# Value products of two attentions: probabilities in f32 as the stationary operand, in place of f16 halves as the moving one

**Profile.** How to read it: one execution, slowest core, us unless ns; L and a number is a source line. 1 busy time by engine, 2 the same in 40 slices (tenths; PEclk the granted TensorE clock), 3 DMA queues, 4 the chain that set the end, 5 groups by cost and what they waited for, 6 DMA issues and landing times.

```text
span 3319.2 us, 51507 instructions
## 1 busy us (share of the span) xinstructions
PE 2923.7 (88%) x15254; PEld 1566.4 (47%) x15254; DVE 1803.7 (54%) x5752; ACT 1785.0 (54%) x3065; POOL 520.4 (16%) x518
## 2 busy tenths in 40 slices
PE   4999989898998989999899998989999899998973
PEld 2453544545454454544545444453544545454442
DVE  4455554655556565564655646465555655656552
ACT  3466555555655555565555655555655555655520
POOL 0101020111102111110111102111120111102015
PEclk9899999999899999999899988999999999999986
DMA  4000000000000000000000000000000000000002
GB/s 133 1 4 4 1 11 1 8 4 8 4 1 8 4 8 4 1 11 1 8 4 8 4 1 8 4 8 4 1 11 1 8 4 8 4 1 11 1 7 29
DMA packets 52790, 29.64 MB, mean 9 GB/s; under 512 B 16729, under 2 KB 49378, under 8 KB 52450
## 3 DMA queue, kind: packets, MB, share of 16 engines
q1 hardware_dynamic: 45538, 23.38, 2.6%
q0 software_dynamic: 6912, 2.18, 0.6%
HBM read 16.04 MB, written 10.63 MB: 8 GB/s over the span
## 4 chain that ended last, share of the span: by engine, by line
issue 45%; PE 42%; POOL 6%; DVE 3%; ACT 2%; DMA 1%; SPq 1%; POOLq 0%; ACTq 0%; DVEq 0%
PE bank L1218 9%; PE bank L1254 5%; PE bank L1244 5%; PE bank L1195 4%; POOL lo L502 4%; PE bank L1255 4%; PE bank L1232 3%; PE bank L1263 2%; PE bank L1303 2%; PE bank L1241 1%; PE bank L1278 1%; POOL small L484 1%; PE bank L1332 1%; SPq L416 1%; PE bank L1222 1%
## 5 line engine op out<-in xcount | busy, mean ns | idle before, releaser
L583 ACT ACTIVATE probs<-bank,lift 128x512 f32<-128x512 f32 (+2 forms) x1024 | 651.0, 636 | 561.3 <-PE bank L1244 558.2
L1218 PE MATMUL bank<-w,hidT 128*128 128x128 f32 x4608 | 676.4, 288 | 25.0 <-DVE acc L886 24.2
L1218 PEld LDWEIGHTS bank<-w,hidT 128*128 128x128 f32 x4608 | 571.9, 192 | 147.7 <-issue 102.0
L897 DVE TENSOR_TENSOR lo<-probs,hi 128x512 f16<-128x512 f32 (+2 forms) x768 | 478.1, 622 | 215.0 <-ACT hi L587 197.8
L502 POOL TENSOR_TENSOR lo<-probs,hi 128x512 f16<-128x512 f32 (+2 forms) x256 | 264.7, 1034 | 1742.3 <-ACT hi L587 1742.3
L565 ACT ACTIVATE hidT<-bank,b 128x512 f32<-128x512 f32 x576 | 371.4, 693 | 264.8 <-PE bank L1195 264.4
L587 ACT ACTIVATE hi<-bank,lift 128x512 f16<-128x512 f32 (+2 forms) x752 | 460.8, 613 | 0.0
L1254 PE MATMUL bank<-hi,V 128*32 128x512 f16 (+2 forms) x1024 | 384.2, 375 | 42.3 <-POOL lo L502 25.0
L1244 PE MATMUL bank<-QKT 32*128 32x512 f16 (+2 forms) x1024 | 380.3, 371 | 0.0
L1255 PE MATMUL bank<-lo,V 128*32 128x512 f16 (+2 forms) x1024 | 374.6, 366 | 0.0
L886 DVE SCALAR_TENSOR_TENSOR acc<-bank,cw,acc 128x128 f32<-128x128 f32 x512 | 173.2, 349 | 341.1 <-PE bank L1218 223.4
(11 more groups left out here) (209 smaller groups left out, 3414.3 us busy)
## 6 DMA issues: line engine op xcount, KB each, us to landing
x<-x_dram SPq DMA_DIRECT2D x17, 256.0 KB, 3.1
xn_d<-xn SPq DMA_DIRECT2D x16, 256.0 KB, 2.3
out_dram<-out_sb SPq DMA_DIRECT2D x16, 256.0 KB, 2.4
hidT<-in_L_ffn_w_dram SPq DMA_DIRECT2D x1, 2048.0 KB
slot_d<-entry,slot POOLq DMA_INDIRECT x128
w_a<-in_L_ffn_W_dram SPq DMA_DIRECT2D x1, 1024.0 KB, 9.7
w_b<-in_L_ffn_V_dram SPq DMA_DIRECT2D x1, 1024.0 KB, 8.9
out_dram<-zero_rows_dram SPq DMA_DIRECT2D x1, 1024.0 KB, 10.9
```

The costliest lines, as they stand in the source:

```text
L583: ins = nc.scalar.activation(probs[:, i % 4, 0:n], b[:, 0:n], ACT.Exp, bias=lift[:, 0:1], scale=ATT_SCALE)
L897: lows.inc(nc.vector.tensor_tensor(lo16[:, slot, 0:n], probs[:, slot, 0:n], hi16[:, slot, 0:n], ALU.subtract))
L1218: ins = nc.tensor.matmul(y, hidT[:, n % 3, c, t * P:(t + 1) * P], w2[:, e, c, :], start=(c == 0), stop=(c == HC - 1 and e != E))
```

**Starting point.**

- time, median of 3 runs: 3315.01 us (3301.36 to 3316.11)
- the profiled execution's span: 3319.2 us
- PE busy: 2923.7 us, 88%, 15254 instructions
- PE weight loads busy: 1566.4 us, 47%
- DVE busy: 1803.7 us, 54%
- ACT busy: 1785.0 us, 54%
- POOL busy: 520.4 us, 16%
- chain that ended last: issue 45%, PE 42%, POOL 6%, DVE 3%, ACT 2%
- L1254 and L1255, products of high and low halves: 384.2 and 374.6 us, 1024 each; PE idle before L1254 42.3 us
- L1263, summing of parts: 1280 records, two for each f32 product; 160 blocks; PE idle before the 128-wide ones 11.1 us
- L1232, filler products: 752, 270.3 us
- L583 and L587, exponentials in f32 and in f16: 651.0 and 460.8 us
- L897 and L502, low halves on DVE and POOL: 478.1 and 264.7 us

**Reference program.**

```python
def sdpa(q, k, v, mask):
    scores = jnp.einsum('bhqd,bhkd->bhqk', q, k) / np.sqrt(HD).astype(np.float32)
    scores = jnp.where(mask, scores, jnp.float32(-1e+30))
    probs = jax.nn.softmax(scores, axis=-1)
    return jnp.einsum('bhqk,bhkd->bhqd', probs, v)
...
x = x + global_latent_attn(rmsnorm(x, norm1_w), g_wq, g_kv_down, g_k_up, g_v_up, g_wo)
x = x + local_gqa_attn(rmsnorm(x, norm2_w), l_wq, l_wk, l_wv, l_wo)
```

**Modification.** The value products take the f32 exponentials as stationary operand, one product for each of the four heads of a unit, and move V with its ones column in f32 (9 columns); they write queries on the partitions at once, into 36 columns per key head of the block's bank, where VectorE divides them. The f16 exponentials, the low halves, the three parts of V, the copy and the summing of parts, and the filler product inside the global units go.

```diff
-        V3 = sb("V3", [P, len(LOCAL), KVH, VROWS], BF16)
+        V = sb("V", [P, len(LOCAL), KVH, VD])
...
-                    ins = nc.scalar.activation(probs[:, i % 4, 0:n], b[:, 0:n], ACT.Exp, bias=lift[:, 0:1], scale=ATT_SCALE)
-                    if first + i in DVE_HIGHS:
-                        evac.inc(ins)
-                    else:
-                        evac.inc(nc.scalar.activation(hi16[:, i % 4, 0:n], b[:, 0:n], ACT.Exp, bias=lift[:, 0:1], scale=ATT_SCALE))
-
-                def oparts_copy(blk, nq, last_unit):
...
+                    evac.inc(nc.scalar.activation(probs[:, i % 4, 0:n], b[:, 0:n], ACT.Exp, bias=lift[:, 0:1], scale=ATT_SCALE))
...
-                def low(i, use, slot, n, high=False):
...
-                def divide(blk, nq):
+                def divide(blk, nq, last_unit):
 
                     k = blk % 2
-                    v.wait_ge(osummed.sem, osummed.at(s, otoks.n + 1))
-                    o = misc[0:nq, 0:H * VD].rearrange("p (j g d) -> p j g d", g=KVH, d=VD)
+                    v.wait_ge(pv.sem, pv.at(s, last_unit + 1))
+                    o = obank[k][0:nq, 0:H * VD].rearrange("p (j g d) -> p j g d", g=KVH, d=VD)
...
-                def values_product(i, slot, g, nq, vblk, blk, first, last):
-
-                    if i in POOL_LOWS:
-                        pe.wait_ge(pool_lows.sem, pool_lows.at(s, POOL_LOWS.index(i) + 1))
-                    else:
-                        pe.wait_ge(lows.sem, lows.at(s, i + 1 - len([k for k in POOL_LOWS if k < i])))
-                    dst = obank[blk % 2][VROWS * g:VROWS * (g + 1), 0:J * nq]
-                    nc.tensor.matmul(dst, V3[:, vblk, g, :], hi16[:, slot, 0:J * nq], start=first, stop=False)
-                    pv.inc(nc.tensor.matmul(dst, V3[:, vblk, g, :], lo16[:, slot, 0:J * nq], start=False, stop=last))
-
-                def sum_parts(blk, nq):
...
+                def values_product(i, slot, g, nq, vblk, blk, use, opens, closes):
+
+                    pe.wait_ge(evac.sem, evac.at(s, use + 1))
                     for j in range(J):
-                        ins = nc.tensor.matmul(misc[0:nq, j * KVH * VD:(j + 1) * KVH * VD], oparts[:, blk % 2, j * nq:(j + 1) * nq],
-                                               const("sum_parts"), start=True, stop=True)
-                    osummed.inc(ins)
+                        at = (j * KVH + g) * VD
+                        ins = nc.tensor.matmul(obank[blk % 2][0:nq, at:at + VD], probs[:, slot, j * nq:(j + 1) * nq], V[:, vblk, g, :],
+                                               start=opens and j == 0, stop=closes and j == J - 1, skip_group_check=True)
+                    pv.inc(ins)
...
-                        if i >= 5 and (qt == 0 or i > ENDS[qt - 1] + 3):
-
-                            keep_warm(1, obank[(qt + 1) % 2])
                         first = g == 0 and kt == 0
                         if first and qt >= 2:
-                            pe.wait_ge(oparts_sb.sem, oparts_sb.at(s, qt - 1))
-                        values_product(i, i % 4, g, P, kt, qt, kt == 0, kt == qt)
+                            pe.wait_ge(otoks.sem, otoks.at(s, qt - 1))
+                        values_product(i, i % 4, g, P, kt, qt, 12 + i, first, g == KVH - 1 and kt == qt)
```

More of the change, by code:

```diff
@@ L41 @@
 W1_SCALE = 64.0
-PARTS = 3
-VROWS = 32
 LOCAL = [(0, 96, 0), (96, 96, 64), (192, 96, 160), (288, 96, 256), (384, 96, 352), (480, 32, 384)]
@@ L59 @@
                ("cos_l", T * HD), ("sin_l", T * HD // 2), ("nsin_l", T * HD // 2),
-               ("negcausal", P), ("negband", P), ("cos1", LEN), ("sin1", LEN), ("iota", E), ("base", E), ("tok", T), ("len", T), ("half", T), ("dump", SLOTS // P * 2),
-               ("sum_parts", KVH * VD)]:
+               ("negcausal", P), ("negband", P), ("cos1", LEN), ("sin1", LEN), ("iota", E), ("base", E), ("tok", T), ("len", T), ("half", T), ("dump", SLOTS // P * 2)]:
     CONST[_n] = (_at, _at + _w)
@@ L105, in shape_constants @@
     put("dump", d.reshape(P, -1))
[L107 to L111, removed]
     return c
@@ L124 @@
 COMBINE_L = [6 + 2 * k for k in range(3 * T - EARLY)]
-DVE_HIGHS = [i for i in range(6, len(GLOBAL_UNITS)) if i % 2 == 1]
-POOL_LOWS = [i for i in range(UNITS) if i % 4 == 2]
-LN_STEPS, VEC_STEPS, L_STEPS, SETUP_A, SETUP_B = 14, 98, 57, 11, 22
+LN_STEPS, VEC_STEPS, L_STEPS, SETUP_A, SETUP_B = 14, 89, 57, 10, 21
 def program(nc, a, out, seqs=SEQS, dbg=None):
@@ L207, in program @@
         QKT = sb("QKT", [P, J + 1, LEN], F16)
-        vf = sb("vf", [P, 2, len(LOCAL), KVH, HD])
-        V3 = sb("V3", [P, len(LOCAL), KVH, VROWS], BF16)
+        V = sb("V", [P, len(LOCAL), KVH, VD])
         probs = sb("probs", [P, 4, LEN])
-        hi16 = sb("hi16", [P, 4, LEN], F16)
-        lo16 = sb("lo16", [P, 4, LEN], F16)
         hidT = sb("hidT", [P, 3, HC, LEN])
         w1 = hidT[:, :, :, :].rearrange("p k c n -> p (k c n)")[:, 0:(E + 1) * HID].rearrange("p (e h) -> p e h", h=HID)
-        oparts = sb("oparts", [P, 2, LEN])
         rden = sb("rden", [P, 2, J, KVH])
@@ L334, in program @@
         squared = Signal("squared", 4)
-        values = Signal("values", 2)
+        values = Signal("values", 3)
         filled = Signal("filled", RING_USES)
         evac = Signal("evac", RING_USES)
-        lows = Signal("lows", UNITS - len(POOL_LOWS))
-        pool_lows = Signal("pool_lows", len(POOL_LOWS))
-        highs = Signal("highs", len(DVE_HIGHS))
         pv = Signal("pv", UNITS)
-        oparts_sb = Signal("oparts_sb", T + 6)
-        osummed = Signal("osummed", T + 6)
         otoks = Signal("otoks", T + 6)
@@ L495, in body @@
                     power(s - 1, l_pow_in, l_pow_out, small1[:, 1, :], small1[:, 0, :])
[L496 to L502, removed]
                 if l0:
-                    G = len(GLOBAL_UNITS)
-                    lows_of(0, [i for i in POOL_LOWS if i < G], 12, lambda i: J * P)
                     power(s, pow_in, pow_out, small[:, R2, :], small[:, MS2, :])
-                    lows_of(G, [i for i in POOL_LOWS if i >= G], 12 + G + 12, lambda i: J * LOCAL[LOCAL_UNITS[i][0]][1])
                     norm_powers(s + 1)
@@ L620, in body @@
                         exps(i, 0, J * P)
[L621 to L624, removed]
                     gelus(HC)
@@ L634, in body @@
                         exps(i, len(GLOBAL_UNITS), J * LOCAL[b][1])
-                        if b and g == 1:
-                            oparts_copy(b - 1, LOCAL[b - 1][1], len(GLOBAL_UNITS) + 4 * b - 1)
                         if l1 and i == 4:
@@ L642, in body @@
                             l1_gate()
-                    oparts_copy(len(LOCAL) - 1, LOCAL[-1][1], UNITS - 1)
                     gelus(3 * HC)
@@ L678, in _ @@
             setup(nc.vector.memset(lift[:, :], LIFT))
-            setup(nc.vector.memset(V3[:, :, :, :], 0.0))
-            setup(nc.vector.memset(V3[:, :, :, HD:VD], 1.0))
+            setup(nc.vector.memset(V[:, :, :, HD:VD], 1.0))
             setup(nc.vector.memset(cw[:, :, E:E + 1], 1.0))
@@ L839, in rsqrt @@
                         chained(nc.vector.scalar_tensor_tensor(rq[:, :], rt[:, 1, :], 1.5, rq[:, :], ALU.add, ALU.mult))
[L841 to L848, removed]
                 def read_g(h):
@@ L854, in read_g @@
                     ts = slice(2 * h, 2 * h + 2)
-                    vec.inc(nc.vector.tensor_tensor(vf[:, 0, ts, :, :], qkv2(h, QK, QK + 32).rearrange("p t (g d) -> p t g d", g=KVH),
+                    values.inc(nc.vector.tensor_tensor(V[:, ts, :, 0:HD], qkv2(h, QK, QK + 32).rearrange("p t (g d) -> p t g d", g=KVH),
                                                     small[:, R1, ts].unsqueeze(2).unsqueeze(3).to_broadcast([P, 2, KVH, HD]), ALU.mult))
@@ L861, in read_l @@
                     if h == 0:
-                        vec.inc(nc.vector.tensor_copy(vf[:, 0, :, :, :], misc[:, 0:len(LOCAL) * 32].rearrange("p (b g d) -> p b g d", g=KVH, d=HD)))
+                        values.inc(nc.vector.tensor_copy(V[:, :, :, 0:HD], misc[:, 0:len(LOCAL) * 32].rearrange("p (b g d) -> p b g d", g=KVH, d=HD)))
                 def gate_difference():
@@ L987, in body @@
                     rope(0, "g", small[:, EPS1, :], read_g)
-                    split_values(T)
                     pick(chained, 0, oh)
@@ L995, in body @@
                     for i in range(G):
-                        low(i, 12 + i, i % 4, J * P, i in DVE_HIGHS)
                         if i == 1:
@@ L1005, in body @@
                             if i == ENDS[q] + 4:
-                                divide(q, P)
+                                divide(q, P, ENDS[q])
                             if i == ENDS[q] + 7:
@@ L1012, in body @@
                         combine()
-                    divide(T - 1, P)
+                    divide(T - 1, P, ENDS[T - 1])
                     oT_copy((T - 1) * P, P)
@@ L1028, in body @@
                     rope(1, "l", None, read_l)
-                    split_values(len(LOCAL))
                     for _ in range(EARLY):
```

(45 more changed lines are left out.)

**Effect.** Run time went up by 33.0%.

| | before | after |
|---|---|---|
| time, median | 3313.32 us | 4408.42 us (4373.47 to 4469.17) |
| ratio after to before, 95% interval | | 1.330 [1.321, 1.339] |
| span of the profiled execution | 3319.2 us | 4431.7 us |
| mean granted clock of TensorE | 0.938 | 0.653 |

A forecast was written before the change was run, and what follows sets the result against it. TensorE was taken to set the pace where the change acts. Full-clock work of +20 us gave near 3335, and 190 us for about a tenth of the attentions at half clock led to 3525 us, range 3290 to 3950.

The forecast's parts named there:

- the clock's term: In both attentions, 9-column products and dropped fillers bring more stretches at 1.2 GHz, adding 190 us.
- the fillers: 512-column products in 27 of 40 global units; removal saves 138 us at full clock but brings more half-clock stretches.
- The work at full clock: Both attentions: global +55 us, local +25 us, waits regained -60 us; sum +20, near 3335 us.
- The failed step: About a tenth of the two attentions, which are about 117 us of each 200, runs at half clock.
- The price of a lost clock: In the attentions, half clock doubles the time: a tenth costs 16 x 12 = 190 us, all of it 1,870.
- off the path: Where the change acts, VectorE and ScalarE are busy near 60%, so their removed work mostly doesn't set the time.

**Why the prediction was wrong: the clock was lost for nearly all of the attentions, not for a tenth.**

The kernel after took 4408 us against 3313, where 3525 had been forecast with a range of 3290 to 3950. The direction was right, and so was the mechanism in its main part, that narrow products would lose TensorE's clock. The size of the clock's term was not, and the second reason given for it, the fillers, was hardly one.

- **The main cause.** In both attentions TensorE ran at 1.2 GHz instead of 2.4, since each value product now loads 96 or 128 f32 weight columns and moves only 9. With the same products and loads but 108 columns moved, the kernel took 3313.13 us, 1.001 [0.998, 1.004] of the kernel before, and the granted clock rose from 0.653 to 0.959. The loss of 1095 us is that of the clock; the exchange of work as such is worth about nothing.
- **The work at full clock: +20 us forecast, and about that as far as the runs can tell.** The prediction priced four products of a global unit at 0.95 us from rows of 128x128 f32 weights with 36 columns, and those of a local unit at 0.70. In the trace after they took 0.92 and 0.62 at full clock, which by the same sum makes it 45 us less. The kernel with 108 columns moved is within 0.4% of the kernel before. Its profiled execution had about 135 us less at half clock (mean clock 0.959 against 0.938), and its wider products cost 0.06 us in each of 640 global units. With these two taken out, the exchange of work comes to some +15 us, an estimate (135 us at half clock taken as worth 54, by the factor of 1.67 below). No run shows the 9-column products at full clock throughout.
- **The failed step: how much of the attentions would lose the clock.** The prediction put it at a tenth, 190 us, since the kernel before showed only short dips behind its sparse stretches. Measured, 2849 of the 3071 us in the two stages ran at half clock, and all sixteen global attentions fell to it within 7 us of their first product. The dips of the kernel before gave no measure of this: the one that was read stood behind head transposes, ten short products at a time with TensorE idle for 1.05 and 1.11 us round them, and the full clock came back in the dense stretch that followed.

```profile
1529.41 0.73 PE L1174 MATMUL bank<-ident,stack 128*128 128x128 f16 x10 [1.05 <-DVE stack L829]
1531.25 1.89 PE L1232 MATMUL bank<-masks,ident 128*128 128x512 f16 x4 [1.11 <-ACT QKT L575]
```

  The new stream has no such gaps once the units run, and in a global attention it went on at half clock for 115 us until wide f16 products followed. The global stage was lost in every one of sixteen sequences or, with 108 columns moved, in none. For that stage a tenth was the mean of two outcomes and not one that occurred. The local stage did show mixtures (one attention of the kernel after ran at a mean clock of 0.83, the others at 0.51 to 0.65).
- **The price of a lost clock was too high.** The prediction took a stage at half clock to last twice as long, 1870 us more in all. A global attention went from 72.2 us (with 108 columns moved) to 120.7, 1.67 times, and with 27 columns moved one and the same local stage took 44 us at full clock and 77 at half, 1.75 times. Four f32 products nearly doubled (0.92 to 1.80 us), but a 512-column f16 score product went from 0.32 to 0.54 from start to start, and the global stage's first 6 us still ran at full clock. The two stages together cost 1122 us more (3071 against 1949 with 108 columns). Had the prediction foreseen the whole loss, its own figures would have given 3335 + 1870 = 5205 us, some 800 above the 4408 measured.
- **The fillers.** Their removal was named as one reason for the loss of clock. It was hardly one. With the fillers put back into the kernel after, it took 4477.61 us in one run, slower still, and its global attentions stayed at half clock. With them taken out of the kernel before, that took 3208.5 to 3308.03 us in four runs, beside 3289.03 to 3327.86, though at a slightly lower clock (0.902 to 0.934, beside 0.935 to 0.948). In its profiled run the global stage became 97 us shorter, where the prediction took off 138 for the fillers.
- **VectorE and ScalarE.** That their work was off the path held: VectorE lost 625 us and ScalarE 432 us of busy time, and even with 108 columns moved and the clock at 0.959 the kernel took 3313.13 us, no less than before.

The Trainium skill, "TensorE: Matmul & The Clock Gate", section "Part 1: The HAM clock gate (the "warmup" mystery)", says that the clock is set by how busy TensorE has been recently, with two levels. The two levels and the fall and rise agree with this trace (0.50 and 1.00). The section "Why this matters for your kernels" on the same page of the Trainium skill advises to avoid idle gaps between bursts. By that advice this kernel should have stayed at 2.4 GHz, since matmul and load records filled 2.00 of 2.00 us as the clock fell; here the measurement decides, and busy records were not enough.

What stays open: why the clock answers to the moved columns, and what decides its level in a local attention. The runs show only that with loads and instruction counts kept, more moved columns, and with them more columns written, brought the clock back. With 27 moved (4149.59 us, one run) ten of sixteen local attentions ran wholly at full clock and the global ones stayed at half; with 108 the global ones ran wholly at full clock. Putting the fillers back into the global stage of the kernel after left the local stage's instructions as they were, and its time at half clock still fell by some 220 us.

**What to carry to other kernels.**

Before turning a product round so that the large operand is stationary, ask how many columns would be moved behind each weight load, and not only whether TensorE is busy. Here a long stream of weight loads with 9 columns behind each lost the clock for nearly the whole stage and made the kernel a third slower, while the same loads with 108 columns behind each took the time of the kernel before. When the clock's level decides, forecast the two outcomes apart, and price the lower one by the mix: here 1.67 to 1.75 times, not 2.

**What the runs showed of the hardware.**

- Added columns behind the same weight loads made the kernel faster by 1095 us: moving 108 columns instead of 9 took 0.98 instead of 0.92 us for four products at full clock.
- In the global attention that was read, the granted clock was 1.00 while the value products of the first three units ran, and fell between 2212 and 2214 us, with TensorE's records covering every window. It stayed at 0.50 for the 115 us that followed, and rose in the stretch of wide f16 products behind it (0.91 in those 10 us).
- One and the same stream ran at either level: with 27 columns moved, a local attention took 44 us at a clock of 1.00 and 77 us at 0.52.
- The fillers of the kernel before (27 in a sequence) held little of its clock: without them its global attentions ran at half clock for 138 us against 106, and the whole run at 0.926 against 0.938.
